# A graph network's kernel: an unused product behind each projection, and attention's sums in twelve and six

**Trace summary.** The page is one execution under the profiler, slowest core; times in us unless marked ns, Lnnn a source line. Parts: engine busy times, 40 slices in busy tenths (PEclk is TensorE's granted clock), DMA queues, the critical chain, the costliest instruction groups (busy, mean ns, idle before and its releaser), DMA issues. The chain is left out here.

```text
span 3544.0 us, 58132 instructions
## 1 busy us (share of the span) xinstructions
PE 2640.1 (74%) x15797; PEld 1993.7 (56%) x15797; DVE 2429.9 (69%) x6652; ACT 1268.0 (36%) x4451; POOL 2552.3 (72%) x2669
## 2 busy tenths in 40 slices
PE   5577887888778856777766666646888888888887
PEld 3466666666666645555554555534565555555555
DVE  6678878778887834434343444436889999999897
ACT  4211111111111111111111111114777777777776
POOL 5577777777777757777777777746777777777773
PEclk8799999999999978888888888866999999999999
DMA  4334444444444435445445545433444444444442
GB/s 126 119 115 116 119 118 117 118 116 118 116 118 118 118 89 139 137 136 137 138 138 139 138 138 138 136 85 103 118 114 118 118 118 119 118 118 117 118 118 58
DMA packets 280833, 424.80 MB, mean 120 GB/s; under 512 B 116420, under 2 KB 198994, under 8 KB 280658
## 3 DMA queue, kind: packets, MB, share of 16 engines
q0 software_dynamic: 126560, 337.39, 34.0%
q1 hardware_dynamic: 108146, 52.96, 5.4%
q10 hardware_dynamic: 46080, 33.90, 3.0%
HBM read 373.01 MB, written 51.00 MB: 120 GB/s over the span
## 5 line engine op out<-in xcount | busy, mean ns | idle before, releaser
L808 POOL DMA_INDIRECT big<-msg,idx x1664 | 1581.6, 950 | 541.0 <-issue 519.7
L1117 PE MATMUL bank<-big,OH 128*128 128x257 f32 x3328 | 947.1, 430 | 282.6 <-DMA big<-msg,idx 282.6
L1321 POOL DMA_INDIRECT big<-msg,gidx x882 | 837.0, 949 | 324.8 <-issue 253.0
L1117 PEld LDWEIGHTS bank<-big,OH 128*128 128x128 f32 x3328 | 680.4, 215 | 415.9 <-DMA big<-msg,idx 301.4
L1686 ACT ACTIVATE big<-big,pr 128x64 f32<-128x64 f32 x2684 | 651.0, 340 | 0.0
L1441 DVE TENSOR_REDUCE cmax<-bank 128x4 f32<-128x512 f32 x882 | 599.3, 682 | 32.0 <-PE bank L1768 28.9
L1783 PE MATMUL bank<-big,OH 128*128 128x260 f32 x1764 | 598.9, 425 | 3.5 <-DVE big L1468 2.7
L1768 PE MATMUL bank<-mixedT,sel 108*128 108x128 bf16 x3528 | 362.1, 228 | 127.4 <-DVE cmax L1441 76.9
L1768 PEld LDWEIGHTS bank<-mixedT,sel 108*128 108x128 bf16 x3528 | 243.6, 101 | 324.6 <-DVE cmax L1441 230.8
L1783 PEld LDWEIGHTS bank<-big,OH 128*128 128x128 f32 x1764 | 279.9, 198 | 11.9 <-issue 5.7
L1147 PE MATMUL bank<-OH 128*98 128x128 f32 x1664 | 198.5, 277 | 96.4 <-DVE OH L972 96.4
(11 more groups left out here) (267 smaller groups left out, 3773.9 us busy)
## 6 DMA issues: line engine op xcount, KB each, us to landing
big<-msg,idx POOLq DMA_INDIRECT x1664, 2.8
big<-msg,gidx POOLq DMA_INDIRECT x882
msg<-y ACTq DMA_DIRECT2D x64, 130.0 KB
msg<-y ACTq DMA_DIRECT2D x64, 128.0 KB
root<-y ACTq DMA_DIRECT2D x64, 128.0 KB
root<-root SPq DMA_DIRECT2D x64, 128.0 KB
xw<-in_x SPq DMA_DIRECT2D x64, 128.0 KB
x<-x1n ACTq DMA_DIRECT2D x64, 128.0 KB
```

The lines of the kernel that those rows point to most:

```text
L808: pool.indirect_dma_start(out=G[:, j, k, 0:D], out_offset=None, in_=msg[0:NODES, :], in_offset=bass.IndirectOffsetOnAxis(ap=idx[:, j, k:k ...
L1117: ins = pe.matmul(pagg[j][:, 0:D + 1], OH[:, j, k, :], G[:, j, k, 0:D + 1], start=(k == 0), stop=False)
L1321: pool.indirect_dma_start(out=G[:, j, k, 0:D + HEADS], out_offset=None, in_=msg3[0:NODES, :], in_offset=bass.IndirectOffsetOnAxis(ap=gidx[ ...
```

**Starting point.**

| What | Value |
|---|---|
| Profiled execution, its own time | 3545.9 us |
| Its span in the profile | 3544.0 us |
| PE (TensorE) busy | 2640.1 us, 74% |
| DVE (VectorE) busy | 2429.9 us, 69% |
| ACT (ScalarE) busy | 1268.0 us, 36% |
| POOL (GpSimd) busy | 2552.3 us, 72% |
| Granted TensorE clock, share of full | 0.904 |
| Gathers of the message stages | 1664 of 950 ns, 541.0 us idle before them |
| Gathers of attention | 882 of 949 ns, 324.8 us idle before them |

**Reference program.**

```
def _sage_conv(x, src, dst, W_proj, b_proj, W_l, b_l, W_r):
    xp = relu(x @ W_proj + b_proj)
    msg_sum = segment_sum(xp[src], dst)
    aggr = msg_sum / maximum(cnt, 1.0)[:, None]
    out = aggr @ W_l + b_l + x @ W_r
    return out / maximum(norm(out), EPS)

h = relu(layernorm(x));  h = relu(sage_conv(h, ...1));  x = x + sage_conv(h, ...2)
h = relu(layernorm(x))
feats = einsum('nf,hfo->hno', h, W)
e = leaky(s_self[:, row] + s_neigh[:, col]) * edge_weight;  alpha = segment_softmax(e)
x = x + relu(segment_sum(alpha * feats[col], row) + bias)
```

**Change tried.** There are five edits. Behind each of the first 39 projections in the first stage, TensorE multiplies the identity by itself into a bank that nobody reads. The first addition into the slots is issued behind the first stage's last tile and not at its tile 46. The last group of a message stage is gathered and summed in 12 chunks, not in 13. The sums of a message stage's last step stand beside the work of the step before it, as in all other steps, and no longer behind its projection. In attention 12 sums are made in the list's own step and 6 in the next, and the exchange of scores comes ahead of the last four of the twelve.

```diff
+LAST_CHUNKS = -(-(EDGES - (GROUPS - 1) * GE) // P)
...
                     digit_rows((tile - 21) // 2, (tile - 21) % 2)
-                if tile == 46:
-                    pool.wait_ge(S4["begun"], 2)
-                    pool.wait_ge(S1["zeroed"], 48)
-                    pool.indirect_dma_start(
-                        out=slot_rows, ...).then_inc(GS["slots"], 16)
+
+            pool.wait_ge(S4["begun"], 2)
+            pool.wait_ge(S1["zeroed"], 48)
+            pool.indirect_dma_start(
+                out=slot_rows, ...).then_inc(GS["slots"], 16)
...
                 project_tile(tile)
+                if tile < WHOLE_AT:
+                    pe.matmul(psum[7][:, 0:P], ident[:, :], ident[:, :], start=True, stop=True)
...
-                    for k in range(CHUNKS):
+                    for k in range(CHUNKS if ahead else LAST_CHUNKS):
...
-                        wait_here(sp, gathered_late[j], (R + 1) * (16 * (CHUNKS - EARLY)))
+                        missing = 0 if ahead else 16 * (CHUNKS - LAST_CHUNKS)
+                        wait_here(sp, gathered_late[j], (R + 1) * (16 * (CHUNKS - EARLY)) - missing)
...
-                    beside = ahead and more
...
-                    if beside:
+                    if ahead:
                         next_rows(range(0, 3))
...
-                    if beside:
+                    if ahead:
                         next_rows(range(3, 5))
...
-                    if beside:
-                        next_rows(range(EARLY, CHUNKS))
+                    if ahead:
+                        next_rows(range(EARLY, CHUNKS if more else LAST_CHUNKS))
                         carry(n, pe.snap(done + 1))
                     project(pe, S, done, wg if last else wpr2, D + 2 * HEADS if last else 2 * D)
-                    if ahead and not beside:
-                        next_rows(range(0, EARLY))
-                        next_rows(range(EARLY, CHUNKS))
-                        carry(n, pe.snap(done + 1))
...
-    SUMS_NOW = 8
+    SUMS_NOW = 12
...
+                if scores:
+                    exchange_scores(done3)
                 while now:
                     sum_rows(s, done, j, now.pop(0), scores, largest)
-                if scores:
-                    exchange_scores(done3)
```

More of the change, by code:

```diff
@@ L433, in _ @@
                     digit_rows((tile - 21) // 2, (tile - 21) % 2)
-                if tile == 46:
-                    pool.wait_ge(S4["begun"], 2)
-                    pool.wait_ge(S1["zeroed"], 48)
-                    pool.indirect_dma_start(
-                        out=slot_rows, out_offset=bass.IndirectOffsetOnAxis(ap=slot_i[:, 0:1], axis=0),
-                        in_=rows_sorted[:, :], in_offset=None, compute_op=ALU.add).then_inc(GS["slots"], 16)
+            pool.wait_ge(S4["begun"], 2)
+            pool.wait_ge(S1["zeroed"], 48)
+            pool.indirect_dma_start(
+                out=slot_rows, out_offset=bass.IndirectOffsetOnAxis(ap=slot_i[:, 0:1], axis=0),
+                in_=rows_sorted[:, :], in_offset=None, compute_op=ALU.add).then_inc(GS["slots"], 16)
         @block.vector
@@ L625, in deviations @@
                                ).then_inc(S1["std"], 1)
-            ahead = 4
             act.sem_inc(S1["counts"], 1)
@@ L641, in _ @@
                     message(tile - 1)
-                if tile % 2 and tile + ahead < NT:
+                if tile % 2 and tile + 4 < NT:
                     deviations((tile + 3) // 2)
@@ L1174, in next_rows @@
                         if chunks[0] == EARLY:
-                            pe.wait_ge(gathered_late[n], (R + (1 + j)) * (16 * (CHUNKS - EARLY)))
+                            missing = 0 if more else 16 * (CHUNKS - LAST_CHUNKS)
+                            pe.wait_ge(gathered_late[n], (R + (1 + j)) * (16 * (CHUNKS - EARLY)) - missing)
                         sum_rows(n, chunks)
-                    if beside:
+                    if ahead:
                         next_rows(range(0, 3))
```

**Estimate beforehand.** The prediction took GpSimd's issue of gathers to set the pace mostly where the change acts. From 3540.7 us it subtracted 3 (first stage), 8 (message stages) and 7 (attention), giving about 3522 us, between 3504 and 3538 us.

**Effect.** Faster: a run takes 0.88% less time than it did.

The changed kernel took 3514.38 us, the median of five runs (3505.84 to 3516.08); the kernel before took 3540.66 us beside it (3538.48 to 3551.84). The ratio is 0.9912, with a 95% interval of 0.9894 to 0.9931. The profiled execution took 3505.84 us, the shortest of the five, so the two profiles lie 40 us apart where the medians lie 26 us apart.

The account below looks back on a forecast made before the run.

Parts of the forecast that it names:

- the other two terms: First stage, 3 us less, and the two message stages, 8 us less.
- the term for attention: Attention: 7 us less, from a buffer that comes free some 4 us earlier with only six sums left.
- The fourteen waits of about 1.1 us: GpSimd's waits for TensorE in attention: once per loop round, perhaps the loop's own cost; little of their 14 us counted.
- The first wait: GpSimd's first wait for TensorE in attention, 8.5 us of 24.1 us, was to halve.
- closing remark: Attention: if GpSimd's repeated waits are real, another 10 us goes.
- sets the pace: Attention: GpSimd's 18 gathers make 22.5 us a step, with VectorE's chain at about the same pace.
- VectorE's lost waits: Attention: VectorE's 46.5 us of waits for the left sums vanish, but mostly into GpSimd's pace.
- The ends of the message stages: Last group of 12 gathers and sums no longer behind the projection: 4 us for each of two stages, 8 us.
- some of the gain returns: Message stage ends: part of the gain comes back as loss, since the projection now stands behind the sums; no size given.
- The first stage: 3 us less, from the moved addition and 1 or 2 us from the unused product if the clock stays high.
- Its cost is hidden: First stage: the unused product takes 0.26 us, or about 0.5 us at low clock, mostly hidden in TensorE's waits for GpSimd.
- The moved addition into the slots: First stage: GpSimd's addition leaves the middle of the last normalisations, 1 to 2 us less.

**Why the prediction was right in its range and wrong in its sum.**

The main cause of the measured outcome is attention's sums. With 12 of 18 in a list's own step and 6 left for the next, alone in the kernel before, the kernel took 3522.35 us for 3547.03 us, a ratio of 0.9932, and the whole change has 0.9912. The left sums end before TensorE's exchange of the one-hot matrices in the middle of the step and no longer behind it. That frees the ring's buffer 5 us sooner and takes away VectorE's wait of 1 us a step for those sums (46.5 us in all; afterwards none but one of 4.1 us at the end). GpSimd's waits for a free buffer fell from 24.1 us to 5.1 us, and its stretch of gathers from 1124.4 us to 1105.0 us, 4 us above what its issue alone needs.

- The prediction gave 3522 us and a range of 3504 to 3538 us; 3514.38 us lies in it. The direction was right. The sum was 18 us, against 26 us by the medians and 31 us by the ratio. That it came so near is in part luck: attention was given 17 us too little, and the other two terms together about 5 us too much.
- The step that failed is the term for attention, "7 us less". It was mis-sized: alone it brought 24 us, of which 19 us lie in GpSimd's stretch of gathers and 3.5 us behind its last gather. The fourteen waits of about 1.1 us were read as coming once per loop round and taken for a possible cost of GpSimd's own loop. The reading was wrong already in the trace of the kernel before: a loop round is four lists, and from 2740 us on the waits came at every third list (at 2740.73, 2808.95, 2877.17 and 2945.43 us, and so on to 3423.32 us). They were waits for sums that TensorE made at its low clock: a sum took 1.18 us there and 0.66 us elsewhere, each list whose left sums met the low clock had such a wait, and no other list had one. With the new sums alone 15 waits were left, 5.1 us in all, and one was longer than the 0.30 us between two gathers. The first wait fell from 8.54 us to 0.79 us and didn't just halve, since the last of the left sums ended 7.3 us sooner, 5.1 us by the four moved sums and 2.2 us by the clock. The prediction's own closing remark, that another 10 us goes if the repeated waits are real, was the right case.
- That GpSimd "sets the pace" in attention was wrong for the kernel before. With one gather of 18 left out for each list it took 3545.24 us for 3545.39 us, so GpSimd followed a chain of the other two engines at nearly its own pace: 22.4 to 22.5 us a step at full clock, and 23.0 us or more where TensorE's clock had fallen, against GpSimd's 22.5 us. It is right for the kernel after: there the same cut took 54.9 us.
- That VectorE's lost waits go into GpSimd's pace was right, and is seen directly: from 2455 us on VectorE waits 59.1 us for gathered rows after the change, and had no such wait before. It is the bound that the gain ran into: of the 46.5 us that VectorE no longer waits, the time shows 24 us.
- The ends of the message stages were given 8 us. Alone they brought a ratio of 0.9990 (0.9978 to 1.0001), about 3.5 us. By the means of three profiles with the new ends and five with the old, they gave 4.5 us in the second message stage, where 4 us was forecast and the profiles with the old ends lie 7 us apart, and 1.3 us in the first. There the sums of 6.7 us left the end and VectorE took over the last sum 4.2 us sooner, but all of that was lost again behind it: 1.2 us in a wait for ScalarE's copy, 1.8 us in two groups of four passes that took 1.9 us for 1.03 us, and 1.6 us in a last projection that took 3.6 us for 1.98 us, both at the low clock. The prediction had that some of the gain returns, but named neither the clock nor the copy.
- The first stage was given 3 us. The unused product alone had a ratio of 0.9993 (0.9982 to 1.0004), which is a gain of 2.5 us at best guess and may be none. Its cost is hidden, as was said. The moved addition into the slots wasn't run alone. In the two profiles with both edits the first gather came at 144.64 and 148.00 us, with the unused product alone at 151.81 us, and without either at 152.62 to 156.50 us. The moved addition's share can be read off: from the normalisation of the last two tiles to the first gather it was 9.96 us in both profiles with the addition behind it, and 11.73 to 12.89 us in the six with the addition in between. That is 1.8 to 2.9 us, where 1 to 2 us was forecast. How the other 5 to 6 us of the profile's 8 us divide between the unused product and the spread stays open. The product of the three single ratios is 0.9915 and the whole change has 0.9912; the intervals leave room for these 2 us.

**What to carry to other kernels.**

Ask of a ring of buffers when its last reader is done, not only how much work each step has: four small sums moved ahead of other work in the same step gave 0.7%. Two engines at the same pace within a per cent look alike in busy times; take one unit of work from one of them and see whether the time or only its waits change. And before a small repeated wait is put down to a loop, count its period against the loop's, and look at TensorE's clock in the step ahead of it: here the waits came every third list in a loop of four, wherever the low clock met the sums that the buffer waited for.

**What the runs showed that was not expected.**

- Before the change attention's stretch wasn't stable: 1122.7 to 1130.9 us in four profiles with the old sums; with the new sums three profiles gave 1103.9 to 1105.0 us. The difference goes with the clock: how often it fell among the left sums, once or twice in a row, differs between the profiles with the old sums, and each time GpSimd waited. With the new sums it fell more often, at next to no cost to GpSimd.
- With the sums gone from a message stage's end, the last projection took 3.59, 3.64 and 3.09 us at the low clock, and the one before it 1.88 us. With the sums between the two, the first took 3.78 us and the last 1.98 us in three of five profiles, and 1.98 or 1.99 us and then 2.88 or 3.39 us in the two others. The page "TensorE: Matmul & The Clock Gate" of the Trainium skill says, in its part on the clock gate, that the throttled state is the default and activity releases it. The trace agrees in part: 1.98 us and 3.6 us are the two levels, and the last projection was slow in each profile in which less work on the engine had gone ahead, but also in two with the sums ahead of it.
- TensorE's added wait of 45.3 us, with the exchange of scores left behind, cost 2.0 us by the medians, which is within the spread of the runs.
